# Second and third MLP layers of a graph-network kernel as three fp32r products in place of one fp32 product

## The chip, the cores and the metric

The kernel runs on one core of one Trainium2 chip. The metric is the device time of one execution in microseconds (us). Runs of one kernel differ by a few tenths of a per cent, and a time here is the median of several.

## The reference

A 4096 x 4096 adjacency matrix `adj` is multiplied eight times from the left to a 4096 x 128 feature matrix. The first five products belong to a bipartite network whose two sides share `adj`; each is followed by a three-layer MLP (128 to 128, leaky ReLU, biases):

```python
def _mlp(x, W1, b1, W2, b2, W3, b3):
    a = jax.nn.leaky_relu
    x = a(x @ W1 + b1, NEG_SLOPE)
    x = a(x @ W2 + b2, NEG_SLOPE)
    return a(x @ W3 + b3, NEG_SLOPE)
for _ in range(3):                                    # returns v of the third round
    v = _mlp(adj @ u, uv_W1, uv_b1, uv_W2, uv_b2, uv_W3, uv_b3)
    u = _mlp(adj @ v, vu_W1, vu_b1, vu_W2, vu_b2, vu_W3, vu_b3)
x = _layernorm(x + v)
x = _layernorm(x + (A_norm(adj) @ x) @ W.T + b)       # L1, scaled by row sums of adj + I
x = _layernorm(x + relu(adj_norm(adj) @ (x @ W) + b)) # L2, the same row sums
x = _layernorm(x + (adj.T @ x) / adj.sum(axis=0)[:, None])  # L3
```

## The kernel before

The eight products with the matrix are eight *sweeps*: four of kind `MLP_U`, then `MLP_LAST`, `CONV_1`, `CONV_2`, `HYPER`. In a sweep the 4096 output rows are eight blocks `i` of 512, and each output block sums over eight input blocks `j`. A matrix block (512 x 512) arrives from HBM by one DMA of 1 MB into one of five `raw` slots and is used in two halves, called *granules*, of two 128 x 512 tiles.

The precision of fp32 is kept by splitting. ScalarE (ACT) writes `mat_hi`, the granule rounded to fp32r; VectorE (DVE) writes `mat_lo = raw - mat_hi`. The feature operand is split in the same way into `u_hi` and `u_lo`. TensorE (PE) then makes three products per tile (lines 913 to 915): hi times hi, lo times hi, hi times lo. One granule is therefore six matmuls of 128 x 512 and is called a *use* below; there are 1024 uses, numbered by `t`. A few granules are `NATIVE`: PE takes `raw` itself as fp32 (line 909), 40 uses in all. There are five slots for split granules, and a slot is free for ACT and DVE again once PE has done the last use of the granule in it. Where a matrix block is needed in one sweep and also in the next and both operands are known, it is loaded once and used twice in a row (*doubled*); the second use adds into a `part` bank. A sweep begins with the uses in `OPENING`, which are mostly used once only, so that the previous sweep's last output blocks have time to become operands.

GpSimd (POOL) adds, in the first four sweeps, each matrix block once to `row_sums` (line 475), 256 adds of 128 x 512 with both inputs in SBUF. The DMA queue of SyncE waits for these adds before it overwrites a `raw` slot.

When an output block has its last use (`tail.done`), its *tail* begins; in the first five sweeps it is: DVE adds the saved part if there is one (`evacuate`), ACT applies the leaky ReLU of the first layer (`leaky1`), PE `dense2`, ACT `leaky2`, PE `dense3`, ACT `leaky3`, PE `natural` (the product with the next sweep's first weight, which also transposes), ACT and DVE split the result into `u_hi` and `u_lo` (`operand`). The first-layer weight is in this way already in the operand. `dense2` and `dense3` are one fp32 matmul of 512 columns each (line 804), `natural` is four fp32 matmuls of 128 columns (line 814). `MLP_LAST` tails have only `dense2`, then `natural` and a normalisation on DVE.

Each engine runs its instructions strictly in the order of the program. The three tables `TENSOR_PLACES`, `SCALAR_PLACES` and `VECTOR_PLACES` write out that order: for each kind of sweep and each step a tuple over `tail.n % 8`, the number of uses after `tail.done` behind which the step stands in that engine's program. ACT and DVE put the splitting of a granule at the `t` at which its slot becomes free. Eight tails make a sweep; tails 0 to 7 are the first sweep's, 8 to 15 the second's. Line 804 also serves `MLP_LAST`, so there are 72 such fp32 products: 64 in the first four sweeps and 8 in the fifth.

## Time and profile before

| | |
|---|---|
| median of 3 runs | 1585.0 us (1583.36 to 1591.09) |
| the profiled execution | 1585.75 us, its span 1583.8 us |
| PE busy | 1558.2 us, 98% |
| DVE busy | 1186.8 us, 75% |
| ACT busy | 947.5 us, 60% |
| POOL busy | 521.3 us, 33% |
| DMA, mean over the span | 249 GB/s |

The span is the time from the first to the last instruction in the trace; what lies around it is 1.95 us. PE, DVE, ACT, POOL are the engines; PEld is the loading of weights into PE, which runs beside its matmuls. A matmul in the rows lasts longer than the distance to the next one, since they are pipelined: the pace is read from the starts. An engine's idle time is put down to what ended it last.

### The profile page before, as it was taken

The numbers are of one execution on the slowest core, as the hardware profiler recorded it, in microseconds if no ns is written. First come the engines' busy times: TensorE is split into PE (matmuls) and PEld (weight loads), VectorE is DVE, ScalarE is ACT, GpSimd is POOL, SyncE is SP. The second block draws the span as 40 slices with busy tenths as digits, with TensorE's granted clock in tenths as the row PEclk, the third lists the DMA queues.
The fourth block names the chain that finished last, engine by engine and source line by source line (L and its number), as shares of the span: only waits on it lengthen the run. The fifth ranks groups of instructions, "written<-read, shape, count | busy, mean of one in ns | idle before, by whom it ended". The sixth has DMA issues, their size and how long they took to land.

```text
span 1583.8 us, 19202 instructions
## 1 busy us (share of the span) xinstructions
PE 1558.2 (98%) x6822; PEld 1238.7 (78%) x6822; DVE 1186.8 (75%) x1435; ACT 947.5 (60%) x1525; POOL 521.3 (33%) x285
## 2 busy tenths in 40 slices
PE   8999999999999999999999999999999999999997
PEld 6778788788887888877888778886888776867776
DVE  6999975776658856688564787668866678988887
ACT  6865554754557555575554655555555456877775
POOL 0479963179742878428352000001000001000000
PEclk9999999999999999999999999999999999999999
DMA  9875665764557646586455566565756488979995
GB/s 372 332 300 215 262 214 211 265 221 178 205 194 289 214 161 213 189 295 210 174 202 206 210 235 218 200 221 215 281 181 218 175 345 322 370 294 399 360 375 216
DMA packets 57244, 394.19 MB, mean 249 GB/s; under 512 B 6528, under 2 KB 7168, under 8 KB 10176
## 3 DMA queue, kind: packets, MB, share of 16 engines
q1 hardware_dynamic: 55728, 390.42, 66.6%
q0 software_dynamic: 560, 1.84, 0.3%
q8 instruction: 56, 0.92, 0.2%
q10 hardware_dynamic: 864, 0.72, 0.1%
q14 instruction: 36, 0.29, 0.1%
HBM read 390.86 MB, written 2.10 MB: 248 GB/s over the span
## 4 chain that ended last, share of the span: by engine, by line
PE 87%; DVE 6%; POOL 4%; ACT 1%; DMA 1%; issue 1%; ACTq 0%; SPq 0%; POOLq 0%
PE acc L913 17%; PE acc L914 17%; PE acc L915 17%; PE part L915 8%; PE part L914 8%; PE part L913 8%; DVE mat_lo L632 4%; PE acc L909 4%; POOL row_sums L475 4%; PE tail L804 3%; PE tail L814 2%; DMA raw<-stream 1%; PE tail L824 1%; ACT mat_hi L503 1%; PE part L862 0%
## 5 line engine op out<-in xcount | busy, mean ns | idle before, releaser
L632 DVE TENSOR_TENSOR mat_lo<-raw,mat_hi 128x1024 fp32r<-128x1024 f32 x696 | 990.9, 1457 | 353.9 <-ACT mat_hi L503 256.7
L503 ACT ACTIVATE mat_hi<-raw 128x1024 fp32r<-128x1024 f32 x568 | 588.9, 1056 | 327.9 <-PE part L915 205.6
L475 POOL TENSOR_TENSOR row_sums<-row_sums,raw 128x512 f32<-128x512 f32 x256 | 491.0, 1918 | 347.8 <-DMA raw<-stream 323.9
L913 PE MATMUL acc<-mat_hi,u_hi 128*128 128x512 f32 x1392 | 576.2, 414 | 11.6 <-DVE mat_lo L632 9.1
L914 PE MATMUL acc<-mat_lo,u_hi 128*128 128x512 f32 x1392 | 543.9, 391 | 0.0
L915 PE MATMUL acc<-mat_hi,u_lo 128*128 128x512 f32 x1392 | 543.7, 391 | 0.0
L913 PEld LDWEIGHTS acc<-mat_hi,u_hi 128*128 128x128 f32 x1392 | 262.3, 188 | 85.8 <-issue 32.4
L914 PEld LDWEIGHTS acc<-mat_lo,u_hi 128*128 128x128 f32 x1392 | 262.4, 189 | 65.5 <-issue 15.6
L915 PEld LDWEIGHTS acc<-mat_hi,u_lo 128*128 128x128 f32 x1392 | 262.2, 188 | 55.5
L913 PE MATMUL part<-mat_hi,u_hi 128*128 128x512 f32 x576 | 232.0, 403 | 0.0
L507 ACT ACTIVATE mat_hi<-raw 128x512 fp32r<-128x512 f32 x256 | 159.3, 624 | 113.3 <-PE part L915 102.8
L915 PE MATMUL part<-mat_hi,u_lo 128*128 128x512 f32 x576 | 225.4, 391 | 0.0
L914 PE MATMUL part<-mat_lo,u_hi 128*128 128x512 f32 x576 | 225.3, 391 | 0.0
L469 POOL TENSOR_TENSOR raw<-raw,ident 128x512 f32<-128x512 f32 x16 | 22.6, 1413 | 472.6 <-DMA raw<-stream 472.6
L913 PEld LDWEIGHTS part<-mat_hi,u_hi 128*128 128x128 f32 x576 | 108.9, 189 | 25.5 <-issue 3.6
L914 PEld LDWEIGHTS part<-mat_lo,u_hi 128*128 128x128 f32 x576 | 108.8, 189 | 25.5 <-issue 3.6
L915 PEld LDWEIGHTS part<-mat_hi,u_lo 128*128 128x128 f32 x576 | 108.8, 189 | 22.8
...
L804 PE MATMUL tail<-out_t,w 128*128 128x512 f32 x144 | 73.1, 592 | 0.6 <-ACT out_t L548 0.6
L548 ACT ACTIVATE out_t<-tail,b_mlp 128x512 f32<-128x512 f32 x72 | 48.3, 675 | 8.1 <-PE tail L804 8.0
L548 ACT ACTIVATE out_t<-out_t,b_mlp 128x512 f32<-128x512 f32 x24 | 17.4, 724 | 59.6 <-DVE out_t L650 59.6
L507 ACT ACTIVATION_READ_ACCUMULATOR mat_hi<-raw 128x1 f32 x256 | 47.8, 187 | 0.0
...
## 6 DMA issues: line engine op xcount, KB each, us to landing
...
```

The source lines that it names most:

```text
L469: nc.gpsimd.tensor_tensor(diagonal_squares(load), diagonal_squares(load), over_tiles(ident[:]), ALU.add).then_inc(diagonal_added, 1)
L475: nc.gpsimd.tensor_tensor(row_sums[:, here], row_sums[:, here], raw_of(g)[:, t * BLOCK:(t + 1) * BLOCK], ALU.add).then_inc(row_added, 1)
L503: nc.scalar.activation(mat_hi[:, split_slot(g), :], raw_of(g), ACT.Copy).then_inc(hi_done, 1)
L507: done = nc.scalar.activation(mat_hi[:, split_slot(g), t * BLOCK:(t + 1) * BLOCK], raw_of(g)[:, t * BLOCK:(t + 1) * BLOCK], ACT.Copy, accu ...
L548: nc.scalar.activation(out_t[n % 2][:], source[:], ACT.Prelu, bias=b_mlp[:, bias:bias + 1], alpha=LEAK).then_inc(act_ready[k], 1)
L632: nc.vector.tensor_tensor(mat_lo[:, split_slot(g), :], raw_of(g), mat_hi[:, split_slot(g), :].bitcast(f32), ALU.subtract).then_inc(lo_done, 1)
L804: nc.tensor.matmul(where[:], w[:, (tail.sweep % 2) * 3 + k, :], out_t[n % 2][:], start=True, stop=True).then_inc(dense_done[k - 1], 1)
L814: done = nc.tensor.matmul(where[:, tile(c)], out_t[n % 2][:, tile(c)], w[:, layer, :], start=True, stop=True)
L909: done = nc.tensor.matmul(target[:], full[:, tile(jt)], raw_of(use.granule)[:, strip], start=start, stop=stop)
L913: nc.tensor.matmul(target[:], high[:, tile(jt)], hi, start=start, stop=False)
L914: nc.tensor.matmul(target[:], high[:, tile(jt)], lo, start=False, stop=False)
L915: done = nc.tensor.matmul(target[:], low[:, tile(jt)], hi, start=False, stop=stop)
```

## The change

In the first four sweeps, for all tails but the last of each sweep (`tail.n % 8 != 7`), `dense2` and `dense3` are no longer one fp32 matmul but three fp32r matmuls of 128 x 512, of operands split in the same way as the matrix: 7 tails x 4 sweeps x 2 layers = 56 products. For that ACT writes `dense_hi` behind `leaky1` and behind `leaky2`, and DVE writes `dense_lo = out_t - dense_hi`, both operands in SBUF; PE waits for `dense_lo` ahead of the first of the three. The six MLP weights are split once, at `t = 14`: `w_hi` on ACT, `w_lo` on DVE, 128 x 768 each. The new buffers lie where `x_res` lies; the load of `x_res` in the fifth sweep therefore waits for the last `dense3` of the fourth. The openings and all the tables of places are new; the number of native granules (20 matrix blocks), of splits (696), of loads (368) and of uses is unchanged.

```diff
-HYPER_NATIVE = (2,)
+HYPER_NATIVE = (3,)
+SPLIT_DENSE = True
 OPENING = {
-    MLP_U: "10 00 32 01 23 22 11 33 55 54 44",
+    MLP_U: "10 00 01 33 11 32 45 54 44",
...
 TENSOR_PLACES = {
-    MLP_U: {"dense2": (3, 3, 4, 2, 4, 2, 3, 1), "dense3": (9, 5, 8, 7, 10, 10, 13, 7), "natural": (11, 9, 16, 10, 12, 12, 22, 8)},
+    MLP_U: {"dense2": (3, 3, 7, 7, 13, 10, 5, 2), "dense3": (8, 9, 13, 11, 16, 15, 13, 3), "natural": (11, 11, 17, 13, 19, 16, 15, 6)},
...
-    MLP_U: {"evacuate": 0, "operand": (11, 9, 18, 11, 13, 13, 28, 9)},
+    MLP_U: {"evacuate": 0, "low1": (0, 0, 0, 1, 0, 0, 0, 0), "low2": (5, 5, 8, 7, 14, 11, 7, 10), "operand": (11, 11, 17, 14, 21, 17, 15, 6)},
...
-ROW_DEGREES = DEGREE_TAIL.done + 9
+ROW_DEGREES = DEGREE_TAIL.done + 8
+WEIGHTS_SPLIT = HALVES * BLOCKS - 2
+def splits_dense(tail):
+    return SPLIT_DENSE and tail.kind == MLP_U and tail.n % BLOCKS != BLOCKS - 1
...
+                        sp.wait_ge(dense_done[1], FIRST_NORMED)
...
+                    if splits_dense(tail) and k < 2:
+                        act.wait_ge(act_ready[k], n + 1)
+                        nc.scalar.activation(dense_hi[n % 2][:], out_t[n % 2][:], ACT.Copy).then_inc(dense_hi_ready[k], 1)
...
+                if t == WEIGHTS_SPLIT:
+                    act.wait_ge(constants_loaded, CONSTANTS)
+                    act.wait_ge(x_natural, BLOCKS)
+                    nc.scalar.activation(w_hi[:], w[:, 0:6, :], ACT.Copy).then_inc(w_hi_ready, 1)
...
+                elif step in ("low1", "low2"):
+                    k = int(step[-1]) - 1
+                    if splits_dense(tail):
+                        dve.wait_ge(dense_hi_ready[k], dense_splits(tail))
+                        nc.vector.tensor_tensor(dense_lo[n % 2][:], out_t[n % 2][:], dense_hi[n % 2][:].bitcast(f32),
+                                                ALU.subtract).then_inc(dense_lo_ready[k], 1)
...
-                    nc.tensor.matmul(where[:], w[:, (tail.sweep % 2) * 3 + k, :], out_t[n % 2][:],
-                                     start=True, stop=True).then_inc(dense_done[k - 1], 1)
+                    layer = (tail.sweep % 2) * 3 + k
+                    if not splits_dense(tail):
+                        nc.tensor.matmul(where[:], w[:, layer, :], out_t[n % 2][:],
+                                         start=True, stop=True).then_inc(dense_done[k - 1], 1)
+                        return
+                    pe.wait_ge(w_split, 1)
+                    pe.wait_ge(dense_lo_ready[k - 1], dense_splits(tail))
+                    nc.tensor.matmul(where[:], w_hi[:, layer, :], dense_hi[n % 2][:], start=True, stop=False)
+                    nc.tensor.matmul(where[:], w_lo[:, layer, :], dense_hi[n % 2][:], start=False, stop=False)
+                    nc.tensor.matmul(where[:], w_hi[:, layer, :], dense_lo[n % 2][:],
+                                     start=False, stop=True).then_inc(dense_done[k - 1], 1)
```

What this does to the order of the instructions is shown at three places. First DVE in the first sweep, before the change, from the operand of tail 0 (the first row) to that of tail 2 (the last row). Here `mat_lo` is the low part of a granule, `u_lo` the step `operand`.

```order
L743 TENSOR_TENSOR u_lo<-tail,u_hi 128x512
L632 TENSOR_TENSOR mat_lo<-raw,mat_hi 128x1024 x14
L743 TENSOR_TENSOR u_lo<-tail,u_hi 128x512
L632 TENSOR_TENSOR mat_lo<-raw,mat_hi 128x1024 x21
L743 TENSOR_TENSOR u_lo<-tail,u_hi 128x512
```

The same stretch of DVE after the change, from just behind the operand of tail 0:

```order
L662 TENSOR_TENSOR mat_lo<-raw,mat_hi 128x1024 x5
L686 TENSOR_TENSOR dense_lo<-out_t,dense_hi 128x512
L662 TENSOR_TENSOR mat_lo<-raw,mat_hi 128x1024 x5
L686 TENSOR_TENSOR dense_lo<-out_t,dense_hi 128x512
L662 TENSOR_TENSOR mat_lo<-raw,mat_hi 128x1024 x6
L779 TENSOR_TENSOR u_lo<-tail,u_hi 128x512
L662 TENSOR_TENSOR mat_lo<-raw,mat_hi 128x1024 x4
L686 TENSOR_TENSOR dense_lo<-out_t,dense_hi 128x512
L662 TENSOR_TENSOR mat_lo<-raw,mat_hi 128x1024 x7
L686 TENSOR_TENSOR dense_lo<-out_t,dense_hi 128x512
L662 TENSOR_TENSOR mat_lo<-raw,mat_hi 128x1024 x8
L779 TENSOR_TENSOR u_lo<-tail,u_hi 128x512
```

Two subtractions of 128 x 512 per tail have come between the granules' low parts.

Second, DVE where the second sweep opens, before the change. `out_t` is the step `evacuate` of tails 8 and 9.

```order
L632 TENSOR_TENSOR mat_lo<-raw,mat_hi 128x1024 x3
L650 TENSOR_TENSOR out_t<-acc,partial 128x512
L632 TENSOR_TENSOR mat_lo<-raw,mat_hi 128x1024 x6
L650 TENSOR_TENSOR out_t<-acc,partial 128x512
L632 TENSOR_TENSOR mat_lo<-raw,mat_hi 128x1024 x5
L743 TENSOR_TENSOR u_lo<-tail,u_hi 128x512
```

The same place after the change:

```order
L662 TENSOR_TENSOR mat_lo<-raw,mat_hi 128x1024 x4
L680 TENSOR_TENSOR out_t<-acc,partial 128x512
L686 TENSOR_TENSOR dense_lo<-out_t,dense_hi 128x512
L662 TENSOR_TENSOR mat_lo<-raw,mat_hi 128x1024 x4
L680 TENSOR_TENSOR out_t<-acc,partial 128x512
L686 TENSOR_TENSOR dense_lo<-out_t,dense_hi 128x512
L662 TENSOR_TENSOR mat_lo<-raw,mat_hi 128x1024
L686 TENSOR_TENSOR dense_lo<-out_t,dense_hi 128x512
L662 TENSOR_TENSOR mat_lo<-raw,mat_hi 128x1024 x4
L686 TENSOR_TENSOR dense_lo<-out_t,dense_hi 128x512
L662 TENSOR_TENSOR mat_lo<-raw,mat_hi 128x1024 x2
L779 TENSOR_TENSOR u_lo<-tail,u_hi 128x512
```

Tail 9 now ends four uses behind tail 8 and not six, and the first `dense_lo` of each tail stands directly behind its `evacuate`.

Third, PE around the first `dense2` of tail 0, before the change:

```order
L914 MATMUL acc<-mat_lo,u_hi 128x512
L915 MATMUL acc<-mat_hi,u_lo 128x512
L804 MATMUL tail<-out_t,w 128x512
L913 MATMUL acc<-mat_hi,u_hi 128x512
L914 MATMUL acc<-mat_lo,u_hi 128x512
```

And after it:

```order
L962 MATMUL acc<-mat_lo,u_hi 128x512
L963 MATMUL acc<-mat_hi,u_lo 128x512
L850 MATMUL tail<-dense_hi,w_hi 128x512
L851 MATMUL tail<-dense_hi,w_lo 128x512
L852 MATMUL tail<-dense_lo,w_hi 128x512
L961 MATMUL acc<-mat_hi,u_hi 128x512
L962 MATMUL acc<-mat_lo,u_hi 128x512
```

One fp32 matmul has become three fp32r matmuls at the same place; for other tails the place has moved as well, as the tuples say (that of tail 4, which ends at `t = 93`, from `t = 97` to `t = 106`, its `dense3` from `t = 103` to `t = 109`).

## Rows read from the trace of the kernel before

**Rows 1.** The page's first part: span, busy time, share, instructions.
```profile
span 1583.8 us, 19202 instructions
PE 1558.2 (98%) x6822; PEld 1238.7 (78%) x6822; DVE 1186.8 (75%) x1435; ACT 947.5 (60%) x1525; POOL 521.3 (33%) x285
```
**Rows 2.** Busy time by stretch: PE, PEld, DVE, ACT, POOL, then clock, DMA.
```profile
0.00:225.00 225.00, 215.93 (x958) 170.94 (x959) 202.24 (x125) 144.98 (x249) 146.35 (x74) 1.00 0.76 289
225.00:420.00 195.00, 195.00 (x864) 156.87 (x863) 129.98 (x95) 112.20 (x202) 109.65 (x61) 1.00 0.61 216
...
615.00:810.00 195.00, 195.00 (x865) 157.03 (x864) 137.87 (x95) 112.89 (x202) 99.42 (x54) 1.00 0.61 216
```
**Rows 3.** Timeline of PE around a `dense2`: start, duration, engine, instruction.
```profile
299.74 0.39 PE L915 MATMUL acc<-mat_hi,u_lo 128*128 128x512 f32 x1
299.96 1.02 PE L804 MATMUL tail<-out_t,w 128*128 128x512 f32 x2
...
301.05 0.40 PE L914 MATMUL acc<-mat_lo,u_hi 128*128 128x512 f32 x1
301.28 0.39 PE L915 MATMUL acc<-mat_hi,u_lo 128*128 128x512 f32 x1
```
**Rows 4.** Groups by line: operation, count, busy us, mean ns, idle before.
```profile
L548 ACT ACTIVATE out_t<-tail,b_mlp 128x512 f32<-128x512 f32 x72 | 48.3, 675 | 8.1 <-PE tail L804 8.0
...
L595 ACT ACTIVATE u_hi<-row_sums 128x512 fp32r<-128x512 f32 x16 | 10.1, 633 | 0.5
...
L656 DVE TENSOR_TENSOR sum_n<-tail,b_rows 128x512 f32<-128x512 f32 x8 | 5.5, 684 | 0.6 <-PE tail L814 0.6
```
**Rows 5.** Busy time by stretch inside the first sweep, columns as in rows 2.
```profile
80.00:107.00 27.00, 25.49 (x113) 19.99 (x112) 27.00 (x15) 17.43 (x34) 23.36 (x11) 1.00 0.68 244
...
128.00:178.00 50.00, 49.09 (x211) 38.48 (x210) 49.70 (x24) 32.06 (x63) 47.48 (x24) 1.00 0.57 209
```
**Rows 6.** Timeline of DVE in the first sweep.
```profile
61.04 24.43 DVE L632 TENSOR_TENSOR mat_lo<-raw,mat_hi 128x1024 fp32r<-128x1024 f32 x13 [0.24 <-ACT mat_hi L507]
...
134.91 15.69 DVE L632 TENSOR_TENSOR mat_lo<-raw,mat_hi 128x1024 fp32r<-128x1024 f32 x7
150.52 0.68 DVE L743 TENSOR_TENSOR u_lo<-tail,u_hi 128x512 fp32r<-128x512 f32 x1
```
**Rows 7.** Timeline of POOL beside it.
```profile
125.97 10.17 POOL L475 TENSOR_TENSOR row_sums<-row_sums,raw 128x512 f32<-128x512 f32 x5
```
**Rows 8.** What PE waited for, 60 to 180 us: us in total, times, longest.
```profile
PE acc L913 <- DVE mat_lo L632: 2.9, 6, 0.6
```
**Rows 9.** Timeline of PE at the end of that stretch.
```profile
174.29 0.39 PE L915 MATMUL acc<-mat_hi,u_lo 128*128 128x512 f32 x1
175.29 0.47 PE L913 MATMUL acc<-mat_hi,u_hi 128*128 128x512 f32 x1 [0.62 <-DVE mat_lo L632]
...
177.53 0.47 PE L913 MATMUL acc<-mat_hi,u_hi 128*128 128x512 f32 x1
```
**Rows 10.** Timelines of DVE, ACT and PE in the second sweep's opening.
```profile
297.02 0.68 DVE L650 TENSOR_TENSOR out_t<-acc,partial 128x512 f32<-128x512 f32 x1
299.44 6.90 DVE L632 TENSOR_TENSOR mat_lo<-raw,mat_hi 128x1024 fp32r<-128x1024 f32 x6 [1.74 <-ACT mat_hi L503]
...
297.74 0.72 ACT L548 ACTIVATE out_t<-out_t,b_mlp 128x512 f32<-128x512 f32 x1 [1.89 <-DVE out_t L650]
...
302.19 0.39 PE L913 MATMUL acc<-mat_hi,u_hi 128*128 128x512 f32 x1
```
**Rows 11.** PE's waits, 180 to 860 us.
```profile
PE tail L814 <- ACT out_t L548: 0.2, 1, 0.2
```
**Rows 12.** Two stalls of PE in the later sweeps, and one stretch's clock.
```profile
920.01 0.77 PE L913 MATMUL acc<-mat_hi,u_hi 128*128 128x512 f32 x1 [3.08 <-DVE mat_lo L632]
...
1409.76 0.50 PE L913 MATMUL acc<-mat_hi,u_hi 128*128 128x512 f32 x1 [2.08 <-DVE u_lo L743]
...
919.10:926.00 6.90, 5.99 (x14) 4.77 (x15) 6.76 (x14) 5.07 (x9) 0.00 (x0) 0.51 0.61 217
```

More of the change, by code:

```diff
@@ L200 @@
+    MLP_LAST: {"dense2": (2, 4, 4, 1, 4, 4, 3, 1), "natural": (2, 5, 8, 6, 5, 8, 11, 2)},
+    CONV_1: {"natural": (4, 5, 1, 7, 5, 11, 3, 0)},
+    CONV_2: {"natural": (6, 12, 12, 10, 7, 13, 9, 3)},
+    HYPER: {"natural": (6, 5, 6, 2, 2, 1, 4, 7)},
 }
 SCALAR_PLACES = {
-    MLP_U: {"leaky1": 0, "leaky2": (4, 4, 5, 3, 5, 3, 4, 2), "leaky3": (10, 6, 9, 8, 11, 11, 14, 8), "operand": (12, 10, 17, 11, 13, 13, 23, 9)},
-    MLP_LAST: {"leaky1": 0, "leaky2": (3, 7, 4, 4, 2, 4, 6, 3), "root": (11, 10, 9, 7, 10, 17, 12, 3), "operand": (13, 14, 15, 16, 15, 19, 24, 7)},
@@ L204 @@
-    CONV_1: {"evacuate": 0, "root": (3, 14, 8, 5, 7, 12, 7, 7), "operand": (8, 17, 14, 7, 9, 12, 7, 8)},
-    CONV_2: {"evacuate": 0, "scale": (12, 11, 7, 10, 3, 14, 7, 5), "root": (12, 20, 9, 12, 9, 17, 16, 10), "normalise": (20, 22, 12, 20, 14, 23, 21, 12), "operand": (22, 24, 14, 20, 19, 23, 21, 12)},
-    HYPER: {"evacuate": 0, "scale": (4, 7, 8, 10, 11, 6, 13, 15), "root": (12, 11, 10, 13, 13, 12, 14, 20), "normalise": (16, 20, 20, 18, 16, 20, 19, 29)},
+    MLP_U: {"leaky1": 0, "leaky2": (4, 4, 8, 8, 14, 11, 6, 3), "leaky3": (9, 10, 14, 12, 17, 16, 14, 4), "operand": (12, 12, 18, 14, 20, 17, 16, 7)},
@@ new lines @@
+    MLP_LAST: {"leaky1": 0, "leaky2": (3, 5, 5, 2, 5, 5, 4, 2), "root": (4, 10, 13, 13, 13, 21, 19, 4), "operand": (6, 15, 15, 16, 15, 25, 23, 6)},
+    CONV_1: {"evacuate": 0, "root": (9, 7, 6, 11, 14, 19, 9, 3), "operand": (12, 11, 20, 13, 15, 22, 15, 5)},
+    CONV_2: {"evacuate": 0, "scale": (7, 13, 13, 11, 8, 14, 10, 4), "root": (8, 21, 14, 23, 11, 22, 17, 7), "normalise": (20, 25, 20, 25, 14, 27, 19, 11), "operand": (20, 25, 20, 25, 15, 28, 20, 11)},
+    HYPER: {"evacuate": 0, "scale": (7, 6, 7, 3, 3, 2, 5, 8), "root": (16, 18, 18, 18, 15, 17, 18, 24), "normalise": (26, 31, 28, 27, 17, 28, 28, 37)},
@@ new lines @@
+    CONV_1: {"evacuate": 0, "sum": (4, 5, 1, 7, 5, 11, 3, 0), "moments": (6, 5, 1, 10, 7, 11, 7, 0), "norm": (9, 7, 6, 11, 14, 19, 9, 3), "normalise": (11, 7, 7, 11, 15, 20, 11, 3), "operand": (12, 11, 20, 13, 15, 22, 15, 5)},
+    CONV_2: {"evacuate": 0, "sum": (7, 14, 13, 16, 8, 17, 11, 5), "moments": (7, 14, 13, 16, 8, 17, 11, 5), "norm": (8, 21, 14, 23, 11, 22, 17, 7), "operand": (20, 25, 20, 25, 15, 28, 20, 11)},
+    HYPER: {"evacuate": 0, "sum": (11, 14, 14, 12, 9, 14, 15, 23), "moments": (11, 14, 14, 12, 9, 14, 15, 23), "norm": (16, 18, 18, 18, 15, 17, 18, 24)},
@@ L214, with dense_splits @@
 }
-ROW_DEGREES = DEGREE_TAIL.done + 9
+ROW_DEGREES = DEGREE_TAIL.done + 8
 COLUMN_DEGREES = TAILS[FIRST_NORMED + BLOCKS + 2].done + 8
+WEIGHTS_SPLIT = HALVES * BLOCKS - 2
 END = len(USES) + 40
+def splits_dense(tail):
+    return SPLIT_DENSE and tail.kind == MLP_U and tail.n % BLOCKS != BLOCKS - 1
+def dense_splits(tail):
+    return sum(splits_dense(x) for x in TAILS[:tail.n + 1])
 def place(places, tail, step):
@@ L287, in gnn_stack, with early_sb @@
         partial = sb("partial", [P, (BLOCKS - 2) * BLOCK])
+        with ExitStack() as early:
+            def early_sb(name, shape):
+                return early.enter_context(nc.sbuf_tensor(name, shape, f32r))
+            dense_hi = [early_sb(f"dense_hi{k}", [P, BLOCK]) for k in range(2)]
+            dense_lo = [early_sb(f"dense_lo{k}", [P, BLOCK]) for k in range(2)]
+            w_hi, w_lo = early_sb("w_hi", [P, 6, FEATURES]), early_sb("w_lo", [P, 6, FEATURES])
         x_res = sb("x_res", [P, NODES])
@@ L351, in gnn_stack @@
         act_ready = [sem(f"act_ready{k}") for k in range(3)]
+        w_hi_ready = sem("w_hi_ready")
+        w_split = sem("w_split")
+        dense_hi_ready = [sem(f"dense_hi_ready{k}") for k in range(2)]
+        dense_lo_ready = [sem(f"dense_lo_ready{k}") for k in range(2)]
         natural_done = sem("natural_done")
```

18 lines of the change are left out of this document (7 added, 11 removed).

## The prediction, written before the changed kernel was timed

> **What bounds the kernel now.** I read the page's first part, then busy time by stretch, the waits of PE, and the timelines of PE and DVE where it waits.
>
> PE is busy 1558.2 of 1583.8 us [rows 1]. By stretch this is sharper: from 225 to 810 us PE is busy for 195.00 of each 195.00 us, at the full clock [rows 2], and between 180 and 860 us it waited once, 0.2 us [rows 11]. There nothing but PE's own instructions sets the time. Its pace comes from the starts: 301.05 to 301.28 is 0.23 us for one fp32r matmul of 512 columns [rows 3], 0.227 as a mean over many such starts; a use of six is 1.362 us. A sweep is 128 uses = 174.3 us, and eight tails bring it to 195 us.
>
> The first sweep is different. DVE is busy 202.24 of 225 us [rows 2], and 27.00 of 27 and 49.70 of 50 us in two stretches of it [rows 5]. The reason stands in the timelines: seven `mat_lo` in a row take 15.69 us, 2.24 us each [rows 6], while POOL beside it makes an add every 2.03 us [rows 7]; in the second sweep, with POOL silent, six take 6.90 us, 1.15 us each [rows 10]. Two engines that read two SBUF operands take turns: beside a POOL add a `mat_lo` costs 1.09 us more. A granule that is used once gives PE only 1.362 us of work, so PE catches up with DVE and waits: six times, 2.9 us as the profile counts it [rows 8]. By the starts it is more: from 174.29 to 175.29 is 1.00 us where 0.227 is due, so 0.77 us lost at this one place [rows 9]. So up to 178 us DVE is the bound as well as PE, and each instruction added to DVE ahead of such a wait moves PE.
>
> **The part on PE.** Between the starts at 299.74 and 301.05 lie one fp32r matmul, the `dense2`, and one fp32r matmul: 1.31 - 2 x 0.227 = 0.86 us for the fp32 product [rows 3]. Three fp32r products of the same size are 3 x 0.227 = 0.68 us. The weight loads are hidden now (PEld 157 of 195 us [rows 2]) and stay so, three small loads for two. Gain 0.18 us x 56 = 9.9 us, 2.5 us per sweep. It comes in full where PE is the bound: sweeps two to four, 3 x 2.5 = **-7.5 us**. The products for the last tail of each sweep stay as they are.
>
> **Added on ACT and DVE.** No row shows `dense_hi`; the nearest is ACT rounding 512 columns from SBUF, 0.63 us (L595). `dense_lo` is nearest to a subtraction or addition of 512 columns, 0.68 us (L656) [rows 4]. That gives 56 x 0.63 = 35 us on ACT and 56 x 0.68 = 38 us on DVE. In sweeps two to four DVE has 57 to 65 us free per sweep and ACT 82 [rows 2], against 9.5 and 8.8 added. In the mass this is hidden; in places it is not.
>
> **Place 1, the first sweep.** From 61.04 us DVE has no pause until PE's wait near 105 us [rows 5, 6]. Three `dense_lo` come between (both of tail 1, the first of tail 2): 3 x 0.68 = 2.0 us. POOL runs out of adds inside that stretch (23.36 of 27 us busy), so the turns lost there would be lost anyway. PE has gained 0.36 us on tail 0. PE is +1.7 us at that point. The second `dense_lo` of tail 2 and the first of tail 3 fall where PE is behind DVE, and cost nothing. From 128 to 178 us DVE is full again and POOL has no gap (47.48 of 50 us); the second of tail 3 and the first of tail 4 stand there. How long 512 columns with both operands in SBUF take beside POOL no row shows. Lower bound 0.68 us, as the `u_lo` at 150.52 (its source is in PSUM, and it was not stretched) [rows 6]; upper bound 0.68 + 1.09 = 1.77 us, a whole turn lost as `mat_lo` loses it. The operands are of `mat_lo`'s kind, so I take the upper: 2 x 1.77 = 3.5 us (1.4 with the lower). PE is then +5.2 us (+3.1) at the wait of 177.5 us.
>
> The Trainium skill (SBUF — State Buffer, "SBUF: two separate sides") speaks against the change here: a DVE operation with two SBUF inputs and a GpSimd operation that reads SBUF hold a shared pair of ports for the whole instruction, so the other one fully blocks. The pace of 2.24 us against 1.15 us agrees. By that rule `dense_lo` waits out a whole POOL add, the upper bound; without it, the lower.
>
> Behind that wait PE alone sets the time. There the order costs something: the `dense2` and `dense3` of tail 4, which ran while PE had to wait for DVE anyway, now stand behind the wait: 2 x 0.68 = +1.4 us. Tails 5 and 6 give back 4 x 0.18 = 0.7 us. The split of the weights at `t = 14` and the first `dense_lo` fall into the start, where PE still waits for what arrives (it is idle for 9 of the first 225 us [rows 2]); two instructions of 0.6 to 0.9 us on each of ACT and DVE: I take +0.5 us (0 to 1). First sweep: 5.2 + 1.4 - 0.7 + 0.5 = **+6.4 us** (4 to 7).
>
> **Place 2, the openings of sweeps two to four.** Before, `evacuate` at 297.02 is followed by `leaky1` at 297.74 to 298.46, the ACT split of a granule, and `mat_lo` at 299.44, DVE idle for 1.74 us [rows 10]. Now `dense_hi` (0.63) and `dense_lo` (0.68) stand between, and DVE stands before `dense_lo` until ACT has done both its steps; the granules of ACT and of DVE behind them are late by 0.6 to 0.7 us per tail, twice within four uses. `dense2` of tail 9 stands behind three uses, 4.1 us after the tail's last use. Its chain is up to one `mat_lo` ahead in the queue (1.15), evacuate 0.68, leaky 0.72, hi 0.63, low 0.68, four hand-overs of 0.1: 4.3 us, plus the about 1 us by which tail 8's wait has made DVE late: 5.3 us. PE waits 1 us per opening, **+3 us** (0 if DVE's lead absorbs it; 12 in the rival below).
>
> **Place 3, the later sweeps.** PE's work is unchanged, only the order is new. The stall of 3.08 us at 920 us, followed by a granted clock of 0.51, the 1.2 GHz level, came when the normalisations of tails 32 and 33 stood on DVE within five uses; now nine uses lie between them. Fourteen matmuls there ran at half clock [rows 12], some 0.2 us extra each: 2.8 us. I take half of the 5.9 us as saved: -3. The wait of 2.08 us at 1409.76 was for the last operand before the eighth sweep; its normalisation now stands three uses (4 us) earlier, so it goes: with half a us around it and the slow clock behind it, -3.3. Against that three `natural` steps (of tails 32, 42, 47) now follow their input at once, and PE must wait for one ACT or DVE step and its hand-overs, 1 us each: +3. Sum **-3.3 us** (-8 to +4).
>
> **The sum.** -7.5 + 6.4 + 3 - 3.3 = -1.4 us on the profiled 1585.75 us: 1584.3. The median shown is 0.75 us below the profiled execution, so 1583.6; I say **1583.5 us**.
>
> **Rivals.**
> - *The gain comes in full.* DVE's lead absorbs the additions in the first sweep and the openings: -9.9 from PE, -6.3 from the two stalls of place 3, +1.5 for the new short waits: 1585.0 - 14.7 = 1570. For it: DVE is only 75% busy, and no wait in 680 us. Against it: rows 5 and 6, no slack on DVE just where it is added. With the first sweep at +1 it would be 1575. Chance 0.27.
> - *The openings turn into DVE stalls.* One mechanism: each of the two early tails stops DVE in front of `dense_lo` for `leaky1` and `dense_hi` (1.4 us) and adds two subtractions (1.4 us), 5.6 us per opening; before the change the lead of DVE over PE here is about 1.5 us (the `mat_lo` that starts at 299.44 takes 1.2 us and PE begins its granule at 302.19 [rows 10]), so 4 us show, 12 over three openings instead of 3. With +6.4 and -7.5 and nothing gained in the later sweeps: 1585 + 11 = 1596. It decides from about 6 us per opening. Against it: a use takes 1.362 us and `mat_lo` 1.15, so DVE regains 0.2 us with every use, and the opening has some 20. Chance 0.14.
> - *The three products are not cheaper than one*: if the first fp32r product paid a refill of 0.2 us behind the others, the 9.9 us vanish and the time is near 1592. Against it: `L913` behind `L915` on another bank pays none [rows 3]. Chance 0.04, within the last two classes.
> - My forecast: 0.55.
>
> **How the numbers follow.** About 0.5%, 8 us, is what a measurement of this kernel tells from no change. The forecast's own range, from the bounds 4 to 7, 0 to 6 and -8 to +4, is 1577 to 1591; taking in most of the first two rivals, 1573 to 1594. Faster by over 0.5% (below 1577): the first rival and a little of the forecast's edge, 0.30. Slower (above 1593): 0.14. Within: 0.56.
>
> **What would show it.** In the changed kernel: the distance over a split `dense2` in the second sweep 0.68 us (0.86 would refute the gain); busy PE for less than 195 us per sweep, near 192.5 plus any wait; `dense_lo` lasting 1.7 to 1.8 us beside POOL in the first sweep and 0.7 us elsewhere; the 178 us wait of PE at 183 us, and the first sweep's last use some 6 us later; in an opening a wait of PE or of its weight loading on `dense_lo` of about 1 us. The forecast falls if the first sweep is not longer, or if the later sweeps, counted from the fifth, move by more than 8 us either way.

## The result, and the profile after: slower by 0.6%

| | before | after |
|---|---|---|
| median | 1584.04 us (11 runs, 1580.34 to 1591.09) | 1594.65 us (11 runs, 1592.57 to 1598.03) |
| profiled execution | 1585.75 us | 1594.65 us, its span 1592.5 us |
| PE busy | 1558.2 us | 1551.3 us |
| DVE busy | 1186.8 us | 1259.8 us |

The ratio is 1.0062, with a 95% interval of 1.005 to 1.0075. The forecast was 1583.5 us, with a range of 1573 to 1594: the kernel is slower, and the median lies just outside the range.

The page's first part after the change, which answers to [rows 1]:

```profile
span 1592.5 us, 19491 instructions
PE 1551.3 (97%) x6878; PEld 1246.4 (78%) x6878; DVE 1259.8 (79%) x1492; ACT 980.9 (62%) x1582; POOL 530.9 (33%) x285
```

PE is busy for 6.9 us less, and the span is 8.7 us longer. So PE stands idle for 15.6 us more than before. The waits of PE over the whole span say for whom (engine, line, waited for: us in total, times, longest):

```profile
PE acc L961 <- DVE mat_lo L662: 11.3, 18, 2.1
PE tail L850 <- DVE dense_lo L686: 11.0, 7, 3.7
PE tail L862 <- ACT out_t L571: 4.5, 3, 3.8
```

The second row is the new instruction itself: PE waits seven times for a `dense_lo`, 11.0 us in all.

The same kernel by stretch, columns as in [rows 2]. The first stretch is 10 us longer than that shown of before, because the first sweep is:

```profile
0.00:235.00 235.00, 215.94 (x963) 172.45 (x964) 205.13 (x137) 152.68 (x262) 145.36 (x74) 0.99 0.73 276
235.00:430.00 195.00, 191.69 (x864) 156.99 (x863) 155.75 (x107) 118.49 (x212) 111.01 (x59) 1.00 0.60 210
...
625.00:820.00 195.00, 193.42 (x878) 159.39 (x878) 152.65 (x109) 120.58 (x216) 105.02 (x57) 1.00 0.61 216
```

Where [rows 2] had PE busy for 195.00 of 195.00 us, it now has gaps of 3.3 and 1.6 us: the work that became shorter is there, but PE doesn't use all of what it freed. DVE has gone from 129.98 to 155.75 us in the second row.

The best measure is the start of each use `t`, read from the trace of each kernel, less its start in the profiled execution before:

| start of use | before, us | after |
|---|---|---|
| t = 60 | 110.8 | +2.3 |
| t = 104 | 177.5 | +5.7 |
| t = 112 | 189.9 | +11.1 |
| t = 176, the first sweep ends | 283.1 | +12.1 |
| t = 304 | 478.6 | +14.3 |
| t = 432 | 673.9 | +14.8 |
| t = 560, the fourth sweep ends | 873.3 | +15.2 |
| t = 1023 | 1573.6 | +8.4 |

So the loss of 8.4 us between these two profiled executions has three parts: first sweep +12.1, sweeps two to four +3.2, later sweeps -6.9. The forecast for the same three was +6.4, -4.5 (-7.5 + 3) and -3.3. The medians differ by 10.6 us: a single execution can stray by 2 to 4 us from its median, and shifts below carry that error.

**The first sweep, 104 to 112.** Between the starts of these two uses 5.4 us are lost, where the forecast had the two moved products, 1.4 us. DVE in the changed kernel at that place (start, duration, engine, instruction):

```profile
183.03 11.21 DVE L662 TENSOR_TENSOR mat_lo<-raw,mat_hi 128x1024 fp32r<-128x1024 f32 x5
194.16 1.74 DVE L686 TENSOR_TENSOR dense_lo<-out_t,dense_hi 128x512 fp32r<-128x512 f32 x1
195.82 2.29 DVE L662 TENSOR_TENSOR mat_lo<-raw,mat_hi 128x1024 fp32r<-128x1024 f32 x1
```

ACT in the same stretch:

```profile
188.31 0.69 ACT L571 ACTIVATE out_t<-tail,b_mlp 128x512 f32<-128x512 f32 x1 [0.92 <-PE tail L852]
189.03 0.63 ACT L575 ACTIVATE dense_hi<-out_t 128x512 fp32r<-128x512 f32 x1
```

And PE:

```profile
187.88 0.39 PE L852 MATMUL tail<-dense_lo,w_hi 128*128 128x512 f32 x1
...
196.05 0.76 PE L850 MATMUL tail<-dense_hi,w_hi 128*128 128x512 f32 x1 [3.70 <-DVE dense_lo L686]
196.61 0.63 PE L851 MATMUL tail<-dense_hi,w_lo 128*128 128x512 f32 x1
197.03 0.63 PE L852 MATMUL tail<-dense_lo,w_hi 128*128 128x512 f32 x1
```

This is tail 4. Its `dense2` is over at 188 us and `dense_hi` is ready at 189.66. DVE has nothing to wait for then, and yet reaches `dense_lo` at 194.16 only, since five granules of 2.24 us stand ahead of it in its queue. PE reaches `dense3` at 192.35 us and stands for 3.70 us (196.05 less 3.70). Use 109, in which it lies, takes 6.63 us, against 1.82 in the same order with an fp32 product; the matmuls behind the wait are also 0.63 us long in place of 0.39, at a granted clock of 0.50 from 196.05 to 198.70 us.

**The opening of the second sweep.** DVE, which answers to [rows 10]:

```profile
305.40 0.68 DVE L680 TENSOR_TENSOR out_t<-acc,partial 128x512 f32<-128x512 f32 x1
307.54 0.69 DVE L686 TENSOR_TENSOR dense_lo<-out_t,dense_hi 128x512 fp32r<-128x512 f32 x1 [1.46 <-ACT dense_hi L575]
308.49 4.63 DVE L662 TENSOR_TENSOR mat_lo<-raw,mat_hi 128x1024 fp32r<-128x1024 f32 x4 [0.26 <-ACT mat_hi L526]
313.04 0.68 DVE L680 TENSOR_TENSOR out_t<-acc,partial 128x512 f32<-128x512 f32 x1
315.18 0.69 DVE L686 TENSOR_TENSOR dense_lo<-out_t,dense_hi 128x512 fp32r<-128x512 f32 x1 [1.46 <-ACT dense_hi L575]
...
317.27 0.68 DVE L686 TENSOR_TENSOR dense_lo<-out_t,dense_hi 128x512 fp32r<-128x512 f32 x1
317.87 7.92 DVE L662 TENSOR_TENSOR mat_lo<-raw,mat_hi 128x1024 fp32r<-128x1024 f32 x4
325.71 1.77 DVE L686 TENSOR_TENSOR dense_lo<-out_t,dense_hi 128x512 fp32r<-128x512 f32 x1
327.41 1.21 DVE L662 TENSOR_TENSOR mat_lo<-raw,mat_hi 128x1024 fp32r<-128x1024 f32 x1
```

and PE behind it:

```profile
316.01 0.47 PE L850 MATMUL tail<-dense_hi,w_hi 128*128 128x512 f32 x1 [1.26 <-DVE dense_lo L686]
...
325.94 0.47 PE L961 MATMUL acc<-mat_hi,u_hi 128*128 128x512 f32 x1 [0.51 <-DVE mat_lo L662]
```

DVE stands twice for 1.46 us ahead of a `dense_lo`, until ACT has done `leaky1` and `dense_hi`; PE then waits for the second of them, and 9 us later for a granule and for the next one; there POOL has begun again (four `mat_lo` in 7.92 us, and a `dense_lo` of 1.77).

### The profile page after: what moved, and what is told of

Same layout as the page of the kernel before. It is cut to its first block, busy times and chain, and to the rows that moved or that the text cites. A ratio compares the mean times of both kernels' runs of the same rounds, so it can differ in the third digit from the quotient of the medians.

```text
span 1592.5 us, 19491 instructions
## 1 busy us (share of the span) xinstructions
PE 1551.3 (97%) x6878; PEld 1246.4 (78%) x6878; DVE 1259.8 (79%) x1492; ACT 980.9 (62%) x1582; POOL 530.9 (33%) x285
## 4 chain that ended last, share of the span: by engine, by line
PE 75%; DVE 19%; ACT 3%; issue 1%; DMA 1%; SPq 0%; ACTq 0%; DVEq 0%
DVE mat_lo L662 16%; PE acc L961 15%; PE acc L962 15%; PE acc L963 15%; PE part L961 7%; PE part L963 7%; PE part L962 7%; PE acc L957 4%; PE tail L862 2%; DVE dense_lo L686 2%; ACT mat_hi L526 1%; DMA raw<-stream 1%; PE tail L845 1%; PE tail L872 1%; PE tail L850 1%
## 5 line engine op out<-in xcount | busy, mean ns | idle before, releaser
L662 DVE TENSOR_TENSOR mat_lo<-raw,mat_hi 128x1024 fp32r<-128x1024 f32 x696 | 1008.2, 1484 | 249.7 <-ACT mat_hi L526 203.6
L498 POOL TENSOR_TENSOR row_sums<-row_sums,raw 128x512 f32<-128x512 f32 x256 | 499.3, 1950 | 354.4 <-DMA raw<-stream 329.8
L961 PE MATMUL acc<-mat_hi,u_hi 128*128 128x512 f32 x1392 | 558.0, 401 | 13.0 <-DVE mat_lo L662 11.3
L686 DVE TENSOR_TENSOR dense_lo<-out_t,dense_hi 128x512 fp32r<-128x512 f32 x56 | 63.3, 1131 | 34.7 <-ACT dense_hi L575 34.7
L862 PEld LDWEIGHTS tail<-w,out_t 128*128 128x128 f32 x320 | 42.4, 194 | 9.1 <-ACT out_t L571 6.2
## 6 DMA issues: line engine op xcount, KB each, us to landing
b_rows<-row_biases ACTq DMA_DIRECT2D x3, 64.0 KB, 12.6
```

The source lines that it names most:

```text
L498: nc.gpsimd.tensor_tensor(row_sums[:, here], row_sums[:, here], raw_of(g)[:, t * BLOCK:(t + 1) * BLOCK], ALU.add).then_inc(row_added, 1)
L662: nc.vector.tensor_tensor(mat_lo[:, split_slot(g), :], raw_of(g), mat_hi[:, split_slot(g), :].bitcast(f32), ALU.subtract).then_inc(lo_done, 1)
L686: nc.vector.tensor_tensor(dense_lo[n % 2][:], out_t[n % 2][:], dense_hi[n % 2][:].bitcast(f32), ALU.subtract).then_inc(dense_lo_ready[k], 1)
L862: done = nc.tensor.matmul(where[:, tile(c)], out_t[n % 2][:, tile(c)], w[:, layer, :], start=True, stop=True)
L961: nc.tensor.matmul(target[:], high[:, tile(jt)], hi, start=start, stop=False)
```

## The experiments

Four explanations were on the table. *The order alone*: the moved steps and new openings cost the time, and the split products are innocent. *DVE's throughput*: what counts is only how much work DVE has ahead of a granule that PE needs. *The place*: PE waits for `dense_lo` directly, and it stands too late in DVE's queue for where PE wants it; the same work elsewhere would cost less. *POOL*: without its adds beside DVE the change would be a gain. Shifts below are starts of uses against the profiled execution before, as in the table above, in us.

**The order without the split.**

```diff
-SPLIT_DENSE = True
+SPLIT_DENSE = False
```

> The changed kernel with its new order of steps, but every second and third layer as one fp32 product again: no dense_hi, no dense_lo (the split of the weights stays). Theory A, the added instructions on DVE and ACT and PE's waits for them cost the time: the first sweep ends within 2 us of the kernel before, sweeps two to four within 1 us each, the later sweeps keep their 7 us gain, so about 1578 to 1580 us (ratio 0.996). Theory B, the new order itself costs the time: the first sweep is again 8 us or more longer and the kernel stays above 1590.

Measured: median 1584.88 us, ratio 1.0001 (0.999 to 1.0012). Shifts: +2.5 at the end of the first sweep, +4.0 at the end of the fourth, -4.2 at the end. PE waits nowhere between 290 and 880 us. So the order by itself is no change: what it costs early it gives back from the fifth sweep on. The loss belongs to the split operands: against this kernel the changed one loses 9.6 us in the first sweep, 1.7 in the next three and 1.3 in the later ones (12.6 us between the profiled executions, 9.8 between the medians).

This kernel is also the right one to compare use by use, since the order is the same. A `dense2` or `dense3` that waits for nothing makes its use 0.22 us longer and the next 0.42 us shorter (1.82 to 2.04, then 1.77 or 1.78 to 1.36). The 1.36 is a plain use, so the product itself takes 0.68 us, and the net gain is 0.20 us per product.

**Without `dense_lo` on DVE.** The 56 subtractions are left out, and the third product takes `dense_hi` again, so PE has the same matmuls; the low part is missing from the result.

```diff
-                        dve.wait_ge(dense_hi_ready[k], dense_splits(tail))
-                        nc.vector.tensor_tensor(dense_lo[n % 2][:], out_t[n % 2][:], dense_hi[n % 2][:].bitcast(f32),
-                                                ALU.subtract).then_inc(dense_lo_ready[k], 1)
+                        pass
...
-                    pe.wait_ge(dense_lo_ready[k - 1], dense_splits(tail))
+                    pe.wait_ge(dense_hi_ready[k - 1], dense_splits(tail))
...
-                    nc.tensor.matmul(where[:], w_hi[:, layer, :], dense_lo[n % 2][:],
+                    nc.tensor.matmul(where[:], w_hi[:, layer, :], dense_hi[n % 2][:],
```

> The changed kernel without the subtraction dense_lo: the third product takes dense_hi again, so PE does the same 168 matmuls and waits for dense_hi alone; 56 DVE instructions are left out (the layers lose precision). Theory A, in its DVE form: the first sweep's excess of 12 us falls to 1 us or less and the openings lose their waits; 1594.6 - 11 - 7 = 1577 us. Theory A in its ACT form (dense_hi delays leaky and the granules' high parts): less than half of that comes back, 1586 or more. Theory B: no change, 1594.

Measured: 1578.58 us, ratio 0.9965 (0.9953 to 0.9977). Shift at the end of the first sweep +1.0 where the changed kernel has +12.1. ACT still makes all 56 `dense_hi`, and PE waits for them three times:

```profile
PE tail L848 <- ACT dense_hi L575: 2.0, 3, 0.7
```

So 56 subtractions on an engine that is busy 79% of the time are worth 16 us of the kernel's 1595. This leaves open whether by their mass or by their place.

**The first sweep in fp32, the others split.**

```diff
-    return SPLIT_DENSE and tail.kind == MLP_U and tail.n % BLOCKS != BLOCKS - 1
+    return SPLIT_DENSE and tail.sweep > 0 and tail.kind == MLP_U and tail.n % BLOCKS != BLOCKS - 1
```

> The changed kernel with fp32 products in the first sweep alone (tails 0 to 7), the order unchanged. If the 12 us of the first sweep come from dense_lo beside the POOL adds and in the queue ahead of PE's dense step, they fall to +1 or +2, and the kernel comes to 1584 us (ratio 1.000); sweeps two to four keep their +1 us each. If the order of the first sweep is the cause, it stays at 1594.

Measured: 1587.96 us, ratio 1.0016 (1.0004 to 1.0029). Shifts: +2.4 at the end of the first sweep, as with the order alone; then +4.9 over sweeps two to four, of which the order alone has 1.5. The 42 products that were to bring 7.5 us there bring a loss of 3.4. Most of PE's waits from 290 to 880 us are for `dense_lo`:

```profile
PE tail L850 <- DVE dense_lo L686: 5.8, 6, 1.4
```

**The order of before in the first four sweeps, that of after from the fifth.** The opening and the places of `MLP_U` are those of before, but for each tuple's last entry, which stays:

```diff
-    MLP_U: "10 00 01 33 11 32 45 54 44",
+    MLP_U: "10 00 32 01 23 22 11 33 55 54 44",
...
-    MLP_U: {"dense2": (3, 3, 7, 7, 13, 10, 5, 2), "dense3": (8, 9, 13, 11, 16, 15, 13, 3), "natural": (11, 11, 17, 13, 19, 16, 15, 6)},
+    MLP_U: {"dense2": (3, 3, 4, 2, 4, 2, 3, 2), "dense3": (9, 5, 8, 7, 10, 10, 13, 3), "natural": (11, 9, 16, 10, 12, 12, 22, 6)},
```

> The four MLP sweeps as before the change (order and fp32 products; only the last tail of each sweep has the new places), and the order of the changed kernel from the fifth sweep on. If the 7 us that the changed kernel gained behind the fourth sweep belong to the order there, this is 1584 - 7 = 1577 us (ratio 0.9955). If they depend on how late the fourth sweep ends or on the clock, less than 3 us are left and it is above 1581.

Measured: 1582.59 us, ratio 0.9991 (0.998 to 1.0002): no change. In the profiled execution the shift goes from +2.6 at t = 560 to -5.4 at the end, so the later sweeps give 7.9 us; the medians differ by 1.1 us only (1583.73 for the kernel before, measured in the same round). The profiled execution before lies 1.7 us above its median of 1584.04 and that of this kernel 1.75 below its own, which accounts for 3.5 of it. Set against the 1584.04 of the table above, and with the +2.6 of the trace taken off, the median says that the new order of the later sweeps is worth about 4 us (1582.59 - 1584.04 - 2.6), not 8. The expectation of 1577 was read from single executions.

**The last steps of tail 4 later.** Only the places of these steps change, the work is the same. `dense3` goes from `t = 109` to `t = 114`, the steps behind it follow:

```diff
+LATER = {id(TENSOR_PLACES): {'dense3': 21, 'natural': 24}, id(SCALAR_PLACES): {'leaky3': 22, 'operand': 25},
+         id(VECTOR_PLACES): {'operand': 26}}
...
 def place(places, tail, step):
+    if tail.n == 4 and step in LATER[id(places)]:
+        return tail.done + LATER[id(places)][step]
```

> The changed kernel; dense3 of tail 4 alone stands five uses later in PE's program (behind t = 114, its natural behind 117), where its dense_lo, which VectorE wrote at 194.2 to 195.9 us, is ready. Theory C, PE stood before dense3 because VectorE runs its own program several uses behind PE's position, though the granules (five slots ahead) were in time: the wait of 3.7 us and the slow clock behind it go, the shift at the end of the first sweep falls from 12 to 7 us, the kernel to about 1590. Rival D, VectorE's total work in the first sweep sets the time: the wait only moves to the next granule and the time stays at 1594.

Measured: 1591.0 us, ratio 1.0044 (1.003 to 1.0057). The shift at t = 112 falls from +11.1 to +5.8, at t = 176 from +12.1 to +7.5, with every subtraction still on DVE. PE's waits between 60 and 235 us now hold one `dense_lo` (that of tail 1) where the changed kernel has two, 6.0 us:

```profile
PE acc L967 <- DVE mat_lo L668: 7.2, 12, 1.0
PE tail L856 <- DVE dense_lo L692: 2.3, 1, 2.3
```

and the `dense3` of tail 4 starts at its turn, with no wait:

```profile
199.57 0.39 PE L969 MATMUL acc<-mat_hi,u_lo 128*128 128x512 f32 x1
199.80 0.39 PE L856 MATMUL tail<-dense_hi,w_hi 128*128 128x512 f32 x1
```

This is what separates place from throughput: the wait did not move to the granules (7.2 us for `mat_lo` here, 7.3 in the changed kernel), and 4.6 us of the first sweep's 12.1 are the place of one step, 3.7 by the medians. The rest is not: the shift at t = 104, +6.5, has not fallen. It is even 0.8 us more than in the changed kernel. Both traces have the same wait of 2.28 us for the `dense_lo` of tail 1, but only here do matmuls at half clock follow it:

```profile
72.50:75.90 3.40, 3.40 (x10) 2.63 (x9) 3.40 (x3) 2.05 (x3) 0.13 (x1) 0.50 0.63 200
```

In the changed kernel the same stretch has a clock of 1.00 and twelve matmuls in place of ten.

**One-column adds on POOL, in both kernels.** All columns but one of each tile are left out of the row sums; all waits stay. The same edit was made once in the kernel before and once in the changed one:

```diff
-                        nc.gpsimd.tensor_tensor(row_sums[:, here], row_sums[:, here],
-                                                raw_of(g)[:, t * BLOCK:(t + 1) * BLOCK],
+                        one = slice(here.start, here.start + 1)
+                        nc.gpsimd.tensor_tensor(row_sums[:, one], row_sums[:, one],
+                                                raw_of(g)[:, t * BLOCK:t * BLOCK + 1],
```

The kernel before with short adds:

> The kernel before the change with POOL's 256 adds to row_sums shortened from 512 columns to one (the row sums are then wrong; all waits stay). It shows what POOL's turns on SBUF cost the kernel before. mat_lo should last 1.22 us everywhere, PE's waits of the first sweep go (4 to 6 us by the starts), so 1579 us.

The changed kernel with short adds:

> The changed kernel with the same shortening of POOL's adds. Theory A (contention): dense_lo lasts 0.69 us everywhere and the first sweep's excess goes; against the kernel before with short adds the changed one is 2 us shorter in the first sweep, and only the opening waits are left (about 1.7 us per sweep against a gain of 2.6), so 1572 to 1577 us, faster than its counterpart. Rival (queue order alone, without contention): it stays 5 us or more above its counterpart.

Measured: 1578.19 us (ratio 0.9959, 0.9942 to 0.9976) and 1568.93 us (0.9904, 0.9889 to 0.9919). Where POOL is short, the changed kernel is the faster one by 9.3 us; where it is not, it is the slower one by 10.6. The groups of DVE in the changed kernel with short adds:

```profile
L663 DVE TENSOR_TENSOR mat_lo<-raw,mat_hi 128x1024 fp32r<-128x1024 f32 x696 | 840.1, 1232 | 389.4 <-ACT mat_hi L527 259.7 <-ACT mat_hi L531 122.1
L687 DVE TENSOR_TENSOR dense_lo<-out_t,dense_hi 128x512 fp32r<-128x512 f32 x56 | 38.7, 691 | 49.0 <-ACT dense_hi L576 48.8
```

and in the changed kernel itself:

```profile
L662 DVE TENSOR_TENSOR mat_lo<-raw,mat_hi 128x1024 fp32r<-128x1024 f32 x696 | 1008.2, 1484 | 249.7 <-ACT mat_hi L526 203.6
L686 DVE TENSOR_TENSOR dense_lo<-out_t,dense_hi 128x512 fp32r<-128x512 f32 x56 | 63.3, 1131 | 34.7 <-ACT dense_hi L575 34.7
```

POOL's adds stretch the mean `dense_lo` from 691 to 1131 ns and the 696 `mat_lo` by 168 us together. The first sweep ends at -6.2 in the one kernel and at -7.9 in the other: it is no longer lengthened by the change at all. Short adds do a second thing that the run does not separate: they let loads start earlier. ACT's waits for loads between 30 and 290 us fall from 5.4 us to 0.3 in the changed kernel and from 6.0 to 0.8 in the one before. That DVE's own instructions are shorter stands in the rows; how much of the time belongs to that and how much to the loads is not shown. Nor is the gain the full 11.2 us that 56 products of 0.20 would give. Up to the fourth sweep's end the two differ by 1.7 us only. One reason is that PE still waits in each opening for a `dense_lo` that no POOL add has stretched:

```profile
PE tail L851 <- DVE dense_lo L687: 3.8, 3, 1.3
```

Another is the fourth sweep, in which the kernel before gains 1.6 us by short adds and the changed one loses 0.6, as the new order also does without the split. Another 3.7 us of their difference come behind the fourth sweep, where both trade the order of before for that of after; and the profiled executions differ by 4.9 us where the medians differ by 9.3. The sign is settled, its size less so.

**Split only where it is covered.** The rule of each tail: fp32 in the first sweep and in the three tails around each opening (`n % 8` of 0, 1 and 7), the split in the other 30 products; the first sweep has the places of before; `dense3` of the tails with `n % 8` of 3, 4, 5 stands two uses later, and so do the steps behind it:

```diff
-    return SPLIT_DENSE and tail.kind == MLP_U and tail.n % BLOCKS != BLOCKS - 1
+    return SPLIT_DENSE and tail.kind == MLP_U and tail.sweep > 0 and tail.n % BLOCKS in (2, 3, 4, 5, 6)
...
-    MLP_U: {"dense2": (3, 3, 7, 7, 13, 10, 5, 2), "dense3": (8, 9, 13, 11, 16, 15, 13, 3), ...
+    MLP_U: {"dense2": (3, 3, 7, 7, 13, 10, 5, 2), "dense3": (8, 9, 13, 13, 18, 17, 13, 3), ...
```

> A version meant to gain: the first sweep in the old order and in fp32; in sweeps two to four only tails 2 to 6 of each sweep (n % 8) take split products, 30 of the 56, none in the openings; dense3 of three of them stands two uses later; from the fifth sweep the new order. PE saves 30 x 0.19 = 5.7 us in sweeps two to four and waits less than 1 us per sweep: 1579 us (ratio 0.997). If dense_lo in the closing part of a sweep still stops PE, it is no better than the order alone, 1583.

Measured: 1579.34 us, ratio 0.9972 (0.9959 to 0.9984): faster than both kernels, by 4.7 us than 1584.04 and by 15 than the changed one. Some of the 4.7 belongs to the order of the later sweeps: with it and no split at all the median was 1582.59, so the 30 products are worth about 3 us of it. Shifts: +0.7 at the end of the first sweep, -1.6 at the end of the fourth, -10.1 at the end. PE's wait for `dense_lo` is nearly gone, 290 to 880 us:

```profile
PE part L968 <- DVE u_lo L786: 1.3, 2, 0.8
PE tail L857 <- DVE dense_lo L693: 0.2, 1, 0.2
```

**The same without the moved places.** Only the choice of products differs from the kernel with the first sweep in fp32:

```diff
-tail.n % BLOCKS != BLOCKS - 1
+tail.n % BLOCKS in (2, 3, 4, 5, 6)
```

> The changed kernel with fp32 in the first sweep and, in sweeps two to four, in the first two tails of each (n % 8 = 0 and 1), those that end in the opening; the order unchanged, 30 split products left. Against the run with only the first sweep in fp32 (1588) PE gives up 12 x 0.18 = 2.2 us. If the openings' dense_lo is what eats sweeps two to four, their shift from the use 176 to the use 560 falls from +4.9 us to about +0.5 and the kernel to 1583. If the late dense3 of tails 3 and 4 of each sweep are the eater, it stays at +4 or more, 1588.

Measured: 1580.32 us, ratio 0.9979 (0.9967 to 0.999). Sweeps two to four go from +4.9 to -1.4. So the 12 split products around the openings, which by their length should save PE 2.4 us, make these sweeps 6.3 us longer. And against the order alone, 1584.88, the 30 products that are left gave 4.6 us. The waits of PE, 290 to 880 us:

```profile
PE tail L850 <- DVE dense_lo L686: 0.7, 2, 0.4
```

The waits in mid-sweep shrink too, although their own steps are as they were: at use 243 from 0.42 us to 0.25, at use 260 from 1.43 to 0.41. Whether the openings had made DVE late for them isn't shown: the changed kernel, with split openings, also waits for 0.41 us only at use 260.

**The opening's second `dense2` two uses later**, and its followers with it. Use 188, in which it stands, is 1.74 us longer than with an fp32 product, 1.26 of them the wait. If place were all, this would go:

```diff
-    MLP_U: {"dense2": (3, 3, 7, ...), "dense3": (8, 9, 13, ...), "natural": (11, 11, 17, ...)},
+    MLP_U: {"dense2": (3, 5, 7, ...), "dense3": (8, 10, 13, ...), "natural": (11, 12, 17, ...)},
...
-    MLP_U: {..., "low2": (5, 5, 8, ...), "operand": (11, 11, 17, ...)},
+    MLP_U: {..., "low2": (5, 7, 8, ...), "operand": (11, 12, 17, ...)},
```

> The kernel with only the first sweep in fp32, and the dense2 of the second tail of each sweep two uses later in PE's program (behind five uses, dense3 and natural one use later). If PE's wait in front of that dense2 (1.3 us per opening) is all that the openings cost, sweeps two to four come down by 3 to 4 us in all, to 1584.5. If VectorE is itself the bound there (two subtractions and two stops ahead of the granules), the wait moves to mat_lo and less than 1.5 us come back.

Measured: 1590.76 us, ratio 1.0041 (1.0026 to 1.0057), against 1587.96 without the shift of place: worse. Sweeps two to four +8.7. Use 188, where the `dense2` stood, goes from 3.55 to 1.36 us, but uses 189 and 190 from 2.08 and 1.36 to 4.29 and 3.24; PE's waits, 290 to 880 us:

```profile
PE tail L850 <- DVE dense_lo L686: 6.5, 5, 2.0
```

The wait moved to the next `dense_lo`, that of the `dense3` of tail 8 in use 189, which had not been moved, and grew to 1.99 us. PE in the second sweep:

```profile
308.71 0.47 PE L850 MATMUL tail<-dense_hi,w_hi 128*128 128x512 f32 x1 [1.99 <-DVE dense_lo L686]
...
311.45 0.63 PE L850 MATMUL tail<-dense_hi,w_hi 128*128 128x512 f32 x1
```

and the stretch behind it, first in this run, then in the one without the shift of place:

```profile
310.30:313.20 2.90, 2.90 (x9) 2.21 (x8) 2.90 (x2) 2.06 (x4) 2.70 (x2) 0.50 0.81 277
307.90:310.80 2.90, 2.90 (x15) 2.28 (x14) 2.90 (x4) 2.87 (x5) 1.13 (x1) 1.00 0.28 88
```

DVE did the same at the same pace in both (from the `evacuate` of tail 9 to that `dense_lo` 4.23 us in either run), so the wait of 1.26 us in front of use 188's product had covered this one. Most of what was lost is not the wait but the clock: the four uses from 188 on go from 8.3 to 10.7 us in the two openings where a half-clock stretch follows the stall, and to 9.1 in the third, where none does. So moving one of the two steps did not help. That DVE's throughput decides in an opening (two stops of 1.46 us for ACT and four subtractions within some 18 us) fits this and the run with fp32 products there, but is not shown: both steps moved together were not tried.

## Why the prediction was wrong, point by point

**The product on PE: right.** 0.68 us for three, 0.20 us saved per product against the forecast's 0.18. The 42 products of sweeps two to four are worth 8.4 us, against 7.5.

**DVE's path up to 178 us: the mechanism and the sum right, the parts partly by luck.** The forecast had PE +1.7 us at its wait near 105 us and +5.2 at that of 177.5; measured are +3.3 at the first (t = 57) and +5.7 at the second (t = 104). The first part came out at twice the forecast: of the three `dense_lo` that it took at 0.68 us each, two stood beside POOL adds and were stretched.

```profile
69.14 1.75 DVE L686 TENSOR_TENSOR dense_lo<-out_t,dense_hi 128x512 fp32r<-128x512 f32 x1
100.52 1.78 DVE L686 TENSOR_TENSOR dense_lo<-out_t,dense_hi 128x512 fp32r<-128x512 f32 x1
```

The second part added 2.4 us where 3.5 were forecast. The doubtful number in it, `dense_lo` beside a POOL add, was taken at its upper bound, 1.77 us, and both instructions took 1.77; alone it takes 0.69. With short adds on POOL the stretch was gone. The Trainium skill (SBUF — State Buffer, "SBUF: two separate sides") has the rule that a DVE operation with two SBUF inputs is fully blocked while a GpSimd operation that reads SBUF holds the shared ports; these rows agree.

**The first sweep behind 178 us: wrong, and the largest miss, +6.4 against +0.7.** The sum said that "Behind that wait PE alone sets the time", and charged the moved products of tail 4 with their 1.4 us. It forgot what kind of wait a `dense_lo` is. A granule's `mat_lo` is made five slots ahead, so DVE may be late by several uses without PE seeing it. A `dense_lo` has no such lead: PE wants it two uses after it stands in the table, and DVE, which just had been the bound, executes its program several uses after PE's position in it. I looked at what the addition does to the granules behind, and not at how late DVE would come to the addition itself. The delayed `dense3` recovered 4.6 us. The wait should have been priced by DVE's lag: at 183 us five granules of 2.24 us stood ahead of it, 11.2 us, and it takes 1.74 itself, while PE had six uses and a `dense2` to do, 8.9 us; the difference is 4.0 us, and the wait was 3.70. Of the 6.4, 2.1 belong to the new order, since the kernel with the order alone also loses them between t = 104 and t = 176.

**The openings: right mechanism, wrong size.** Forecast 1 us each, 3 in all. Use by use against the order alone, and with 0.2 us of gain put back per product, they cost 3.3 us in the second sweep and 1.7 in the third and the fourth, 6.7 together. The wait that the chain of 5.3 us gave as 1 us was 1.26 in every opening and made its use 1.74 us longer. What the sum left out is the granule and the `dense_lo` behind it in the second sweep, where POOL begins again: 1.6 us there. The rival with 4 us per opening named the same stop, and was further off on the other side (12 us).

**Mid-sweep: missed.** The uses with the `dense3` of tails 12, 13, 19, 22 and 27 (243, 260, 350, 414, 478) lose 3.9 us, of which the forecast said "In the mass this is hidden; in places it is not" and then counted only the openings. At 243 and 260 PE waits for the `dense_lo` (0.83 and 0.41 us), behind 350 and 478 for a `u_lo` of the next operand (0.70 and 0.28), which on DVE stands behind that `dense_lo`. DVE busy for 150 to 160 of 195 us isn't free to answer within a use or two. Sweeps two to four then add up: -8.4 from the products, +6.7, +3.9, and +1.5 that the order costs at the end of the fourth sweep, which leaves 0.5 us unexplained of +3.2.

**The later sweeps: -6.9 in the profiled execution, in the range of -8 to +4, but not by the steps named.** Of the two stalls of [rows 12] the first went, and the second, for the last operand before the eighth sweep, shrank from 2.08 to 0.85 us. Of the three `natural` steps priced at 1 us each, that of tail 42 waits for nothing, that of tail 47 for 0.69 us, and that of tail 32 for 3.82. ACT, then PE, in the changed kernel:

```profile
900.65 0.72 ACT L571 ACTIVATE out_t<-out_t,b_mlp 128x512 f32<-128x512 f32 x1 [1.89 <-DVE out_t L680]
901.39 1.28 ACT L636 ACT_TABLE_LOAD   x1
...
902.83 2.93 ACT L526 ACTIVATE mat_hi<-raw 128x1024 fp32r<-128x1024 f32 x3
905.66 0.67 ACT L571 ACTIVATE out_t<-tail,b_mlp 128x512 f32<-128x512 f32 x1
...
906.38 2.08 PE L862 MATMUL tail<-w,out_t 128*128 128x128 f32 x8 [3.82 <-ACT out_t L571]
```

The square root of the degrees with its table load of 1.28 us stands between `leaky1` and `leaky2` of that tail now, and three granules behind it, all ahead of the `leaky2` that PE waits for. In the kernel before the load came ahead of `leaky1`, and `natural` stood four uses behind `dense2` and waited for nothing. PE then runs at the half level (a granted clock of 0.50 from 905.6 to 912.4 us). It is the same mistake as at tail 4: a helper's queue counted by instructions that belong to the step, not by those that stand ahead of it. That the medians give these sweeps only about 4 us, near the forecast's 3.3, rests on single profiled executions beside medians, and stays open within 3 us.

**The signs.** That the change doesn't pay because DVE pays more than PE gets was in the prediction, at a chance of 0.14, and its 1596 us lie near the measured time by luck: the rival put its extra loss into the openings, 12 us, where 6.7 were lost, and had the first sweep at the forecast's +6.4, where 12.1 were. The first sweep missed by 5.7 us and sweeps two to four by 7.7; the later sweeps gave 3.6 back.
